# Table writes, plan fields and a small product moved across or behind the seam of a two-stage kernel

### What does this kernel compute?

```python
x = x + xattn(layernorm(x), ctx, ...)           # 16 heads, 257 context rows
x = x + linear_attn(layernorm(x), ...)          # causal, 16 heads
h = layernorm(x)                                # T = 1024 rows
shared = silu(h @ shared_wg.T) * (h @ shared_wu.T) @ shared_wd.T
scores = sigmoid(h @ gate_w.T)
topw, topi = top_k(scores, 8); topw = topw / topw.sum(-1)
buf[e, pos] = h[tok]                            # rows sorted by expert
out_buf = (silu(buf @ expert_wg) * (buf @ expert_wu)) @ expert_wd
routed = sum over the 8 of out_buf[e, pos] * topw
x = x + shared + routed
```

### What does the change do?

`EARLY`, the number of the last tile's table writes that GpSimd issues ahead of the seam, goes from eight to six; an existing loop in the second stage issues the others (`for j in range(EARLY, K)`), ahead of the wait for the item tables. The second half of `plan` moves to the start of VectorE's program in the second stage. TensorE's product that turns the fields moves behind the first shared product of the second stage.

```diff
--- before.py
+++ after.py
@@ -81,7 +81,7 @@
 BIAS = 2
 PLAN = 2
 KEEP = 3
-EARLY = K
+EARLY = 6
 WRITE = 8
 
 
@@ -867,7 +867,7 @@
 
             def plan():
                 dve.drain()
-                cnt, more, more2, end, start, own, picked, q4, col = d.cnt, d.more, d.more2, d.end, d.start, d.own, d.picked, d.q4, d.col
+                cnt, more, more2, end, start, own = d.cnt, d.more, d.more2, d.end, d.start, d.own
                 V.tensor_scalar(more[:, :], cnt[:, :], float(BLK), None, ALU.is_gt)
                 dve.drain()
                 a, spare = more, more2
@@ -883,22 +883,6 @@
                 dve.drain()
                 V.scalar_tensor_tensor(own[:, :], end[:, :], pidx, spare[:, :], ALU.is_gt, ALU.mult)
                 dve.drain()
-                for f, values in enumerate((iota_e, start[:, :], cnt[:, :], ones[:, 0:E])):
-                    V.tensor_tensor(picked[:, f, :], values, own[:, :], ALU.mult)
-                dve.drain()
-                V.tensor_reduce(q4[:, :], picked[:, :, :], AX.X, ALU.add)
-                dve.drain()
-                e, first, held, valid = (q4[:, i:i + 1] for i in range(4))
-                block_nr, rem = col[:, 4:5], col[:, 5:6]
-                V.tensor_scalar(block_nr, pidx, 1.0, first, ALU.add, ALU.subtract)
-                V.tensor_copy(col[:, 0:1], valid)
-                V.tensor_copy(col[:, 2:3], e)
-                dve.drain()
-                V.scalar_tensor_tensor(rem, block_nr, float(-BLK), held, ALU.mult, ALU.add)
-                V.scalar_tensor_tensor(col[:, 3:4], block_nr, float(2 * E), e, ALU.mult, ALU.add)
-                dve.drain()
-                V.tensor_tensor(col[:, 3:4], col[:, 3:4], valid, ALU.mult)
-                V.scalar_tensor_tensor(col[:, 1:2], rem, float(P), valid, ALU.is_gt, ALU.mult).then_inc(d.s_picked, 1)
 
             def on_shared(n, j, c):
                 k = j % 2
@@ -1553,6 +1537,24 @@
                 dve.sem_inc(tick, 1)
                 V.tensor_copy(ia[item.q][:, :], columns(dst, item)).then_inc(s_ia, 1)
 
+            dve.drain()
+            start, own, picked, q4 = d.start, d.own, d.picked, d.q4
+            for f, values in enumerate((iota_e, start[:, :], cnt[:, :], ones[:, 0:E])):
+                V.tensor_tensor(picked[:, f, :], values, own[:, :], ALU.mult)
+            dve.drain()
+            V.tensor_reduce(q4[:, :], picked[:, :, :], AX.X, ALU.add)
+            dve.drain()
+            e, first, held, valid = (q4[:, i:i + 1] for i in range(4))
+            block_nr, rem = col[:, 4:5], col[:, 5:6]
+            V.tensor_scalar(block_nr, pidx, 1.0, first, ALU.add, ALU.subtract)
+            V.tensor_copy(col[:, 0:1], valid)
+            V.tensor_copy(col[:, 2:3], e)
+            dve.drain()
+            V.scalar_tensor_tensor(rem, block_nr, float(-BLK), held, ALU.mult, ALU.add)
+            V.scalar_tensor_tensor(col[:, 3:4], block_nr, float(2 * E), e, ALU.mult, ALU.add)
+            dve.drain()
+            V.tensor_tensor(col[:, 3:4], col[:, 3:4], valid, ALU.mult)
+            V.scalar_tensor_tensor(col[:, 1:2], rem, float(P), valid, ALU.is_gt, ALU.mult).then_inc(d.s_picked, 1)
             V.memset(itab[:, :].rearrange("a (t n) -> a t n", n=4 * (P + 1))[:, :, 0:4], 0)
             V.memset(row[0:1, 0, 0:E], 1.0)
             V.tensor_scalar(row[0:1, 1, 0:E], cnt[0:1, :], float(P), None, ALU.is_gt)
@@ -1701,14 +1703,14 @@
                     last = mm(sd_ps[j % 2][:, :], tiles[j % 2].ht[:, c, :], sdn[:, c, :], start=c == 0, stop=c == IC - 1)
                 last.then_inc(s_sd, 1)
 
+            pe.wait_ge(d.s_sl, 32 * SHB)
+            for j in range(2):
+                shared_turn(j)
+            shared_gu(0)
             pe.wait_ge(d.s_picked, 1)
             for f in range(4):
                 last = mm(bank[7][0:1, f * E:(f + 1) * E], col[:, f:f + 1], ident[:, 0:E], start=True, stop=True)
             last.then_inc(s_turned, 1)
-            pe.wait_ge(d.s_sl, 32 * SHB)
-            for j in range(2):
-                shared_turn(j)
-            shared_gu(0)
             for j in range(2, SHB):
                 shared_turn(j)
             for j in range(1, SHB):
```

### What does the profiler show before the change?

One profiled execution on the slowest core, in us unless ns is written; L12 is line 12 of the kernel. 1 busy time (PEld: TensorE's weight loads), 2 busy tenths in 40 slices (PEclk: granted clock), 3 DMA queues, 4 the chain that ended last, 5 costly groups with the idle time before them and its releaser, 6 DMA issues. The chain is left out here.

```text
span 1286.9 us, 31742 instructions
## 1 busy us (share of the span) xinstructions
PE 1224.3 (95%) x9830; PEld 924.4 (72%) x9831; DVE 735.3 (57%) x1509; ACT 594.7 (46%) x1184; POOL 395.8 (31%) x312
## 2 busy tenths in 40 slices
PE   5999999999999999999999799999999999999993
PEld 4887788787887887878876347766777676667661
DVE  4445665756656657566557745556555556655550
ACT  2443433433434434334342165566655656656551
POOL 0002012030030120300303324566654656756442
PEclk9999999999999999999999999999999999999997
DMA  6732110210201102101011277999999999999986
GB/s 222 290 112 50 44 44 19 69 36 12 76 20 51 38 19 70 36 27 53 10 55 63 74 265 247 317 325 332 304 301 282 310 324 337 348 284 317 261 235 106
DMA packets 67369, 205.44 MB, mean 160 GB/s; under 512 B 16063, under 2 KB 18495, under 8 KB 56912
## 3 DMA queue, kind: packets, MB, share of 16 engines
q1 hardware_dynamic: 43392, 159.78, 34.4%
q0 software_dynamic: 23888, 44.40, 16.4%
HBM read 177.32 MB, written 37.03 MB: 167 GB/s over the span
## 5 line engine op out<-in xcount | busy, mean ns | idle before, releaser
L457 POOL TENSOR_TENSOR rstd<-vep,half 128x1 f32<-128x1 f32 x32 | 20.8, 650 | 546.6 <-DVE vep L632 546.6
L973 PE MATMUL bank<-ch,wkh 128*128 128x256 f32 x512 | 157.9, 308 | 11.1 <-DVE cl L651 7.6
L557 ACT ACTIVATE kt<-bank,colb 128x256 f32<-128x256 f32 x128 | 60.7, 474 | 224.1 <-PE bank L975 224.1
L1534 DVE TENSOR_TENSOR gul<-wgu,guh 128x2048 fp32r<-128x2048 f32 x54 | 123.9, 2294 | 56.4 <-ACT guh L1450 56.3
L1641 PE MATMUL ebank<-guh,xth 128*128 128x512 f32 x380 | 154.8, 407 | 1.3 <-DVE xtl L1539 0.8
L1378 POOL DMA_INDIRECT xg<-xn_rows,ig x95 | 124.6, 1312 | 89.7 <-issue 64.7
L1643 PE MATMUL ebank<-guh,xtl 128*128 128x512 f32 x380 | 149.0, 392 | 0.0
L1642 PE MATMUL ebank<-gul,xth 128*128 128x512 f32 x380 | 148.3, 390 | 0.0
L975 PE MATMUL bank<-ch,wkl 128*128 128x256 f32 x512 | 145.7, 285 | 0.0
L974 PE MATMUL bank<-cl,wkh 128*128 128x256 f32 x512 | 145.6, 284 | 0.0
L1671 PE MATMUL ebank<-wd,ht 128*128 128x512 f32 x292 | 134.3, 593 | 0.8 <-ACT ht L1435 0.8
(11 more groups left out here) (242 smaller groups left out, 2455.2 us busy)
## 6 DMA issues: line engine op xcount, KB each, us to landing
wgu<-in_egu SPq DMA_DIRECT2D x54, 1024.0 KB, 8.3
wd<-in_edn SPq DMA_DIRECT2D x54, 512.0 KB, 6.3
sgu<-in_egu SPq DMA_DIRECT2D x17, 1024.0 KB, 9.2
craw<-in_ctx SPq DMA_DIRECT2D x32, 514.0 KB, 3.2
sdn<-in_edn SPq DMA_DIRECT2D x17, 512.0 KB
wqkv<-in_wqkv SPq DMA_DIRECT2D x1, 3072.0 KB, 18.3
second_sums<-x1b SPq DMA_DIRECT2D x9, 256.0 KB, 4.0
xa<-in_x SPq DMA_DIRECT2D x8, 256.0 KB, 2.9
```

The costliest lines, as they stand in the source:

```text
L973: mm(out, wkh[:, c, w], h[:, c, :], start=c == 0, stop=False)
L1534: V.tensor_tensor(gul[par][:, :, :], wgu[w][:, :, :], guh[par][:, :, :].bitcast(F32), ALU.subtract).then_inc(s_w["gu_low"], 1)
```

### What were the times without the change?

| what | before |
|---|---|
| time, median of 3 runs | 1288.37 us (1285.55 to 1289.27) |
| the profiled execution's own time | 1288.79 us |
| its span in the trace | 1286.9 us |
| TensorE busy | 1224.3 us, 95% |
| VectorE, ScalarE, GpSimd busy | 57%, 46%, 31% |
| mean granted TensorE clock | 0.989 |

### Faster or slower?

New time over old: 0.9971, so close to no change.

| what | before | after |
|---|---|---|
| time, median of 22 runs each | 1288.38 us (1285.25 to 1290.67) | 1283.86 us (1281.19 to 1287.77) |
| ratio, 95% interval | | 0.9971 (0.9964 to 0.9978) |
| span of the profiled execution | 1286.9 us | 1281.0 us |

What follows compares the result with a forecast made beforehand. The prediction took the seam, held by the last engine to arrive, as the bound: 2.5 us from its earlier opening and up to 1.2 from the clock, -2.5 to -3.7 us with some lost to later loads, gave 1285.2 us, range 1281.5 to 1289.

Steps and rivals of the forecast that it cites:

- the last to arrive is GpSimd: At the seam: GpSimd's eighth table write, ending at 740.30 us, holds it; with six writes it opens near 738.05, 2.5 us earlier.
- every engine must have ended the first stage: At the seam between attention and expert stage: no engine starts the expert stage before all have left the attention stage.
- VectorE's part: Ahead of the seam: moving VectorE's half of the plan, some 2.2 us, lets its last addition end near 737.3 us.
- The work behind the seam: Behind the seam: moved work returns, not on TensorE; item table some 1.5 us later, while TensorE has shared products needing none.
- The feared wait for rows: Behind the seam: late writes delay slot table and gathers, TensorE waits 4 to 5 us for rows: 1290.5 us; slower 0.08.
- The clock: Behind the seam, 741.0 to 743.4 us: granted clock 0.50 after long idleness; shorter idleness may keep part, up to 1.2 us.
- Passing through: Later expert stage: TensorE works 396.29 of 400 us, so an earlier start should pass through, though loads are nearly as tight.

### Why was the prediction right in time and wrong in cause?

**The main cause.** Ahead of the seam VectorE made the second half of the plan before its last addition (the sum of the last shared tile), and SyncE's last store waits for that addition. In the kernel before SyncE issued this store at 739.56 us, and its first load of the second stage at 740.55:

```profile
739.56 0.33 SPq L429 DMA_DIRECT2D out_rows<-am  x1
740.55 0.34 SPq L1324 DMA_DIRECT2D wgu<-in_egu  x1
```

In every trace, with six or eight writes ahead and with the plan moved or not, SyncE began the second stage 0.66 us after it had issued that store, and TensorE, where it had work, 0.69 to 0.70 us after. With the second half of the plan behind the seam, TensorE idles 1.97 us there instead of 4.38, and with the field product behind the first shared product it has work at once. With these moves alone, all eight table writes staying ahead of the seam, the kernel ran 2.8 us faster (1.3 to 4.4), at the same 1.97 us of idleness; the whole change gave 3.7 us (2.8 to 4.6). VectorE's addition ends 0.03 us before the store's issue begins, so which of the two the seam waits for is not told apart; the moved half of the plan delays both.

**The step that failed: "the last to arrive is GpSimd".** The prediction read the table write ending at 740.30 us, just ahead of TensorE's start at 740.58, as what held the seam, and drew 2.5 us from the two writes that leave. With six writes alone GpSimd was done at 736.98 and TensorE still idled until 740.24; the time fell by 0.6 us (-0.5 to 1.8). With eight writes and the plan moved, TensorE started at 736.82 while GpSimd issued writes until 738.93. That every engine must have ended the first stage does not hold for GpSimd's writes: both kernels open their stages with `nc.Block(no_gpsimd_drain=True)`, and no run was made without this option. The size came right by luck: two writes, from 737.77 to 740.30, are 2.53 us, and VectorE's move is worth 2.41.

**VectorE's part was right in size and in place.** The prediction put its addition 2.2 us earlier. It ends 0.91 us behind TensorE's last product (734.75 against 733.84), where it ended 3.33 behind (739.53 against 736.20), 2.4 us earlier. It was only taken for the second-last arrival.

**The work behind the seam cost nothing, as said.** The prediction let TensorE turn the fields after its first shared product, at no cost. The fields were picked at 738.36 and the field product ran at 740.74, behind the first shared product. Putting it back to the head, with all else of the change in place, cost everything: TensorE idled 4.59 us, and the time was that of the kernel before (ratio 1.0004).

**The feared wait for rows did not come.** The prediction's way to a slower kernel was late writes that delay the slot table and the gathers. The writes did land late: the slot table's load was issued 8.2 us behind TensorE's first product instead of 3.0. But the gathers began 15.6 us after TensorE's last product ahead of the seam in both kernels (749.42 after, 751.79 before), and TensorE's first gathered rows, at 758.24, waited for ScalarE for 0.75 us as before, not for a transfer.

**The clock was under-sized locally, and its worth in the time looks small.** The prediction allowed up to 1.2 us, from a stretch of 2.4 us at a granted clock of 0.50. That level lasted longer: from 740.58 to 745.60 us the clock was 0.51 in the mean. From the first product behind the seam to the first expert product the stretch shrank by 1.83 us, at a granted clock of 1.00 (2.4 GHz) over 10 us, where it had been 0.75. The Trainium skill, "TensorE: Matmul & The Clock Gate", Part 1, says that activity releases the throttle and that the clock follows how busy TensorE has been. The traces agree at the seam, with 0.50 (1.2 GHz) behind idle stretches of 4.38, 4.53 and 4.59 us and 1.00 behind 1.97; elsewhere the clock also fell without a pause, to 0.65 from 38 to 41 us of the trace before, where TensorE had been busy since 30 us without a break. But a kept clock by itself bought little: with TensorE kept busy by idle transposes across the unchanged seam it reached the first expert product 2.09 us earlier, and the time moved by 0.4 us (-0.6 to 1.5). The mean granted clock of all runs says the same: it is 0.9903 in the kernel before (35 runs), 0.9912 in the changed one (22) and 0.9915 with TensorE kept busy (11), and among runs of one and the same kernel 0.001 more goes with 0.6 to 0.7 us less. By that the clock's part in the change is some 0.7 us, an estimate from these runs.

**Passing through.** That an earlier start "should pass through" holds for the change in the main: behind the first expert product its trace gave back 0.7 us of 4.24, and that of the kernel with all eight writes ahead and the rest moved 1.6 us of 4.13. It was not seen for TensorE or the loads alone: TensorE 2.1 us earlier gave 0.4 us, and loads some 2.4 us earlier with TensorE late gave none. Later TensorE works 396 of 400 us at a DMA share of 0.99. That late loads took TensorE's lead is seen in one trace; with the later down-weight loads cut to a quarter the lead still did not show in the times, and in the trace of that run the clock fell at a later pause. How the loss divides between the two is open, and so is the exact share of the clock in the 3.7 us.

### What carries over to other kernels?

The engine that ends last in the trace ahead of a seam need not be the one that opens it: look for an event at a constant distance ahead of the opening (here SyncE's store, 0.7 us), and move one candidate alone to see which one takes the opening along. When work is moved behind a seam, move its first user behind other work too, else the engine that matters waits there instead. Here neither a lead of TensorE alone nor one of the weight loads alone showed in the time, and both together did, in a stage where both are nearly full; that this fullness is the reason was not shown.

### What did the runs show of the hardware?

- GpSimd's issue of indirect writes did not hold the other engines at the seam: with eight writes ahead of it TensorE began the next stage at 736.82 us, 2.1 us before GpSimd had issued the last one (738.93). Both stages are opened with `no_gpsimd_drain=True`; what the seam does without this option was not tried.
- From the end of SyncE's last issue ahead of the seam to its first behind it took 0.66 us in all eight traces, and to TensorE's first product 0.69 to 0.70 us in seven; in the eighth TensorE waited for the fields.
- The clock can fall in one execution and not in another at the same place. It fell between 35 and 45 us, to 0.66 to 0.83 in the mean, in five of the eight traces, and stayed at 1.00 in three. The pauses behind the last shared products left it at 1.00 in the kernel before and after, and at 0.66 in the mean of 764 to 769 us in one execution with TensorE kept busy at the seam and lighter loads.
